# Second layer's bias in the tanh of a two-layer recurrence, eight cores

## The diff under test

The bias of layer 1 (b_ih + b_hh) is no longer put into PSUM by a matmul of a matrix of ones. Two DMAs on ScalarE's queue bring its two parts into SBUF with one output per partition (elements of 4 bytes, 256 for each DMA), GpSimd adds them, and the activation of layer 1 adds the sum as its per-partition bias. As the two halves of the outputs have different biases there, each activation of layer 1 with 98 columns becomes two with 49. The first product of `h_hi` with `ih1` now starts the PSUM group. Layer 0 is as it was.

```diff
+        b_second = sb("b_second", [P, 2, MH])
+        bias_second = sb("bias_second", [P, MH])
...
             split_biases(b_rest, bp_rest)
             pool.wait_ge(s_bias_lo, 2)
+            pool.wait_ge(s_second, 32)
+            link(pool.tensor_tensor(bias_second[:, :], b_second[:, 0, :], b_second[:, 1, :], ALU.add))
             setup(pool.memset(x1b[CH:WROWS, :], 1.0))
...
             act.dma_start(b_rest[:, :], ...).then_inc(s_biases, 16)
+            with nc.allow_non_contiguous_dma(reason="a bias for each of a layer's outputs"):
+                for i, first in enumerate((H, BIASES + H)):
+                    act.dma_start(b_second[:, i, :], biases[0:1, first:first + H].rearrange("o (m p) -> (o p) m", p=P)
+                                  ).then_inc(s_second, 16)
             act.wait_ge(s_trig, 1)
...
-                a.activation(h_hi[l][:, :, to:to + SEG], z, ACT.Tanh, scale=1 / WSCALE).then_inc(hi_ready, 1)
-                if not rough:
-                    a.activation(full, z, ACT.Tanh, scale=1 / WSCALE).then_inc(full_ready, 1)
+                high = h_hi[l][:, :, to:to + SEG]
+                outs = [(high, hi_ready)] if rough else [(high, hi_ready), (full, full_ready)]
+                for of, ready in outs:
+                    if l == 0:
+                        a.activation(of, z, ACT.Tanh, scale=1 / WSCALE).then_inc(ready, 1)
+                        continue
+                    for m in range(MH):
+                        last = a.activation(of[:, m, :], z[:, m, :], ACT.Tanh, bias=bias_second[:, m:m + 1],
+                                            scale=1 / WSCALE)
+                    last.then_inc(ready, 1)
...
-                    shared(z, bias("layer1")[:, ms], every[:, 0:SEG], start=(m == 0))
                     for k in range(KH):
                         for p, h in halves(0)[0:1 if rough else 3]:
-                            shared(z, weight("ih1", p)[:, k * H + m * P:k * H + (m + 1) * P], h[:, k, cols])
+                            shared(z, weight("ih1", p)[:, k * H + m * P:k * H + (m + 1) * P], h[:, k, cols],
+                                   start=(m == 0 and k == 0 and h is h_hi[0] and p == 0))
```

More of the change, by code:

```diff
@@ L321, in tower @@
         s_whi_first = sem("weights_ih0_low_ready")
+        s_second = sem("second_biases_loaded")
         s_wload = [sem(f"weights_loaded{i}") for i in range(3)]
```

## The program it belongs to

```
h = conv1d(x, w_eff)                       # x: (8, 750, 64), kernel of 16 taps, h: (8, 735, 64)
h = h + rnn(layernorm(h))                  # two layers of 256 units, then a 256 -> 64 output layer
h = h + tree_ffn(layernorm(h))             # depth 7, a path per token, gelu(|logit|) as weights

def _rnn_layer(inp, W_ih, W_hh, b_ih, b_hh):
    pre = inp @ W_ih.T + (b_ih + b_hh)
    h = tanh(pre[t] + h @ W_hh.T)          # for t = 0 .. 734, starting from zeros
```

## Where the time went without the edit

| what | value |
|---|---|
| profiled execution, its own time | 136.51 us |
| its span, slowest core (all: 131.8 to 134.8) | 134.8 us |
| PE busy | 110.5 us (82%), 2307 matmuls |
| DVE busy | 93.8 us (70%) |
| ACT busy | 45.8 us (34%), 172 instructions |
| POOL busy | 54.9 us (41%) |
| chain of waits | PE 55%, DVE 11%, DMA 10%, issue 5%, POOL 5%, SPq 5%, ACT 4% |
| matmuls with a bias of layer 1 (`pairs<-every,bias_w`, 128x49) | 82, two in each of 41 turns |

### One profiled run, no edit

The page is one execution under the profiler, slowest core; times in us unless marked ns, Lnnn a source line. Parts: engine busy times, 40 slices in busy tenths (PEclk is TensorE's granted clock), DMA queues, the critical chain, the costliest instruction groups (busy, mean ns, idle before and its releaser), DMA issues.

```text
span 134.8 us, 5640 instructions; the slowest of 8 cores (131.8 to 134.8 us)
## 1 busy us (share of the span) xinstructions
PE 110.5 (82%) x2307; PEld 93.3 (69%) x2307; DVE 93.8 (70%) x300; ACT 45.8 (34%) x172; POOL 54.9 (41%) x177
## 2 busy tenths in 40 slices
PE   5977534299699998898896489999999999999930
PEld 5967513398599898888886376558776777877620
DVE  1478377993268877777745979899399669937660
ACT  3445312556436665564462112260320032010000
POOL 7330239889800000000200677000398548846820
PEclk9999995559959999999999955999999999999996
DMA  3794899999400000000000000000000000000002
GB/s 25 183 284 119 137 182 253 224 228 231 99 15 10 5 5 5 5 5 2 11 11 12 9 4 5 0 0 5 0 0 0 5 5 0 0 7 2 2 5 66
DMA packets 8903, 7.30 MB, mean 54 GB/s; under 512 B 3978, under 2 KB 7466, under 8 KB 8874
## 3 DMA queue, kind: packets, MB, share of 16 engines
q1 hardware_dynamic: 8476, 6.89, 23.9%
q10 hardware_dynamic: 398, 0.01, 0.2%
HBM read 6.59 MB, written 0.20 MB: 50 GB/s over the span
## 4 chain that ended last, share of the span: by engine, by line
PE 55%; DVE 11%; DMA 10%; issue 5%; POOL 5%; SPq 5%; ACT 4%; ACTq 1%; DVEq 0%; POOLq 0%
PE pairs L1297 55%; DMA w_f<-w_dram 7%; DMA b_rest<-biases_dram 3%; SPq L461 2%; DVE w_f L997 1%; DVE weighed L1011 1%; DVE h_lo L766 1%; DVE xt L887 1%; SPq L458 1%; POOL summed L667 1%; SPq L464 1%; ACT h_hi L1207 1%; SPq L456 1%; DVE xb L984 1%; POOL summed L663 1%
## 5 line engine op out<-in xcount | busy, mean ns | idle before, releaser
L1297 PE MATMUL pairs<-h_hi,w_hi 128*128 128x49 f16 x492 | 35.7, 190 | 1.2 <-issue 1.1
L1297 PEld LDWEIGHTS pairs<-h_hi,w_hi 128*128 128x128 f16 x492 | 26.8, 100 | 3.2 <-issue 2.6
L1297 PE MATMUL pairs<-h_hi,w_lo 128*128 128x49 f16 x324 | 26.7, 186 | 0.5 <-issue 0.5
L1207 ACT ACTIVATE h_hi<-pairs 128x98 f16<-128x98 f32 x82 | 19.7, 255 | 21.4 <-PE pairs L1297 21.1
L1297 PE MATMUL pairs<-h_lo,w_hi 128*128 128x49 f16 x324 | 24.1, 186 | 0.5 <-issue 0.2
L766 DVE TENSOR_TENSOR h_lo<-h_f,h_hi 128x98 f16<-128x98 f32 x52 | 13.6, 263 | 13.6 <-ACT h_f L1209 12.7
L1297 PEld LDWEIGHTS pairs<-h_hi,w_lo 128*128 128x128 f16 x324 | 19.1, 97 | 0.7 <-issue 0.7
L1297 PEld LDWEIGHTS pairs<-h_lo,w_hi 128*128 128x128 f16 x324 | 18.4, 97 | 1.2 <-DVE h_lo L766 0.4
L1297 PE MATMUL pairs<-w_p,w_f 128*128 x144 | 19.0, 286 | 0.0
L638 POOL TENSOR_TENSOR rs<-rs,mhalf 128x2 f32<-128x2 f32 x3 | 2.2, 729 | 37.3 <-DVE rs L866 37.3
L1297 PEld LDWEIGHTS pairs<-w_p,w_f 128*128 128x128 f16 x144 | 12.7, 98 | 4.7
(11 more groups left out here) (214 smaller groups left out, 247.2 us busy)
## 6 DMA issues: line engine op xcount, KB each, us to landing
w_f<-w_dram SPq DMA_DIRECT2D x4, 512.0 KB, 10.4
w_f<-w_dram SPq DMA_DIRECT2D x4, 256.0 KB, 11.6
early<-taps_dram SPq DMA_DIRECT2D x2, 256.0 KB, 5.2
early<-weights_dram SPq DMA_DIRECT2D x1, 512.0 KB, 8.1
w_f<-w_dram SPq DMA_DIRECT2D x4, 128.0 KB, 10.2
early<-weights_dram SPq DMA_DIRECT2D x1, 384.0 KB, 7.2
w2t_f<-w_top_dram SPq DMA_DIRECT2D x2, 192.0 KB, 4.2
w_f<-w_dram SPq DMA_DIRECT2D x6, 64.0 KB, 4.3
```

The source lines that it names most:

```text
L1207: a.activation(h_hi[l][:, :, to:to + SEG], z, ACT.Tanh, scale=1 / WSCALE).then_inc(hi_ready, 1)
L1297: return mm(z, w, x, start=start, stop=True, skip_group_check=True)
```

## Forecast, written ahead of the run

TensorE's matmuls and the loop of a layer's states were taken to bound the turns together. Exact turns +1.4, rough turns +0.8, stops and saved matmuls -1.5, loads +0.3 summed to +1.0 us: 139.4 us, between 137.2 and 142.0.

## Timing with the edit

New time over old: 1.0793, so slower.

The changed kernel takes 146.94 us (median of four runs, 146.31 to 147.42) against 137.27 us before (median of four on the same chip): ratio 1.0793, 95% interval 1.0717 to 1.0869. It is slower by some 8%, outside the forecast range of 137.2 to 142.0 us.

A forecast was written before the change was run, and what follows sets the result against it.

The forecast's parts named there:

- the price of the new activation: ScalarE, layer 1's tanh: an activation of 49 columns takes 0.21 us and the next starts 0.11 us later.
- three starts of 0.11 plus 0.21 us: Layer 1's four activations in an exact turn, against 0.40 us before: its full tanh ends 0.12 us later.
- Layer 1's loop: Loop of layer 1's states in exact turns: grows from 1.06 to 1.18 us and becomes longer than TensorE's work.
- +0.05 us in 28 turns, +1.4 us: Exact turns: layer 1's loop at 1.18 us outlasts TensorE's 1.13 us of matmuls, adding 1.4 us in all.
- +0.8 us: Rough turns, where the loop decides: layer 1's high tanh ends 0.06 us later in each of 13 turns.
- The bound: Turns before the change: TensorE's 1.13 us of matmuls and the 1.06 us loop of a layer's states are nearly equal.
- Two matmuls less: TensorE, each turn: removing the two bias matmuls takes away 0.05 us of its work.
- the saving with the stops: TensorE's issue waits: 82 fewer matmuls save part and a longer turn hides in the rest, -1.5 us by estimate.
- The hope that the longer turn hides in the stops of TensorE: TensorE's issue waits, 0.53 us before 128 matmuls, absorb the turns' growth; part of the -1.5 us.
- The loads: At the start: 512 elements of 4 bytes come beside the load the chain waits for, +0.3 us.
- The strongest way to slower: Exact turns: nothing absorbed, layer 0's tanh held up, +0.12 us in 28 turns, 143.5 us; slower by over 2%: chance 0.26.

## Review

### Why the prediction was wrong

**The main cause.** The kernel is 8% slower because layer 1's tanh became four activations with a bias operand in series in every exact turn, 0.89 us in place of 0.40, inside a loop that also has to pass through VectorE and four matmuls. With the bias operand left out of these four activations the kernel took 136.84 us instead of 146.94, and with the operand kept and the activations whole 137.08 us. Everything else in that loop takes 0.66 us, taken from the changed kernel's exact turn (1.55 - 0.89). With this one figure the turns of four other kernels come out too, each with its own activations' time (the first three leave layer 1's bias out or give both halves the same, and serve to measure only):

| activations of layer 1 in an exact turn | their time, us | plus 0.66 | turn measured, us | time of the kernel, us |
|---|---|---|---|---|
| two of 98 columns, no operand (matmuls removed) | 0.40 | 1.06 | 1.07 | 134.37 |
| four of 49, no operand (matmuls removed) | 0.52 | 1.18 | 1.19 | 136.84 |
| two of 98 with the operand (matmuls removed) | 0.58 | 1.24 | 1.24 | 137.08 |
| four of 49 with the operand: the change | 0.89 | 1.55 | 1.55 | 146.94 |
| the same, matmuls put back (another chip) | 0.88 | 1.54 | 1.54 to 1.55 | 147.59 |

In the first row the loop of layer 0, whose activations take the same 0.40 us, is as long as layer 1's.

The cut alone adds 0.12 us and the operand alone 0.18 us (two instructions at 0.09). Together they add 0.49 us, not 0.30, since the operand is paid by each instruction and there are now four. Beside the kernel before, either one alone was hidden by what the removed matmuls saved (ratios 1.0001 and 0.998, with intervals of up to 0.9% to each side); only both together are not.

**The step that failed** is the price of the new activation. The prediction took an activation of 49 columns as 0.21 us with the next starting 0.11 us later, by scaling rows that had no bias operand. Without the operand those figures are right: 0.211 us and 0.10 us. With it they are 0.303 and 0.19 us. The sum had a slip besides: three starts of 0.11 plus 0.21 us end 0.14 us after the 0.40, not 0.12. Layer 1's loop was forecast at 1.18 us, and is 1.55 us; the term "+0.05 us in 28 turns, +1.4 us" measured +7.3 us in the exact turns, and "+0.8 us" in the rough turns +2.1 us (on the slowest cores; by the medians of the eight cores +9.7 and +1.7 us). The Trainium skill, "ScalarE: Activation LUTs", section "What ACT_TABLE_LOAD costs", states that each per-partition pointer operand adds about 93 ns to an activation. This case's traces agree: 346 against 257 ns at 98 columns, 303 against 211 ns at 49.

**The bound was named, the slack was not.** That TensorE and the loop of the states are of nearly one length before the change holds: 1.13 us of matmuls and 1.06 us of loop were forecast, the turn with the matmuls removed is 1.07 us. The 1.13 us was a little long, since three turns before the change took 1.08 us on average with all 42 matmuls (42.60 to 45.85 us). So there was little slack for a loop that grows by 0.49 us. Not all of it came through: the 28 exact turns took 37.75 us before, 1.35 on average with the stops of TensorE and the longer last turns (VectorE's other work stands ahead of `h_lo` there, 0.22 us at 65.18 and 0.40 at 67.99), and 45.02 us after, 1.61 on average, so 0.26 us a turn is the net loss on these cores (0.35 by the medians of the eight), in which the saved matmuls and the swallowed stops are already counted. Against the kernel with the matmuls removed and the activations as before (34.95 us) it is 0.36 us a turn.

**The matmuls.** Two matmuls less were put at 0.05 us a turn, and the saving with the stops at 1.5 us, of which 82 of 128 times 0.5 us make 0.3 and the rest stood on no row. A stop is time in which TensorE waits for nothing that the profile shows. Removed alone, beside the same loads, they save 2.5 us (136.89 to 134.37 us). With the long loop in place they save nothing that shows: putting them back gave 147.59 us on another chip (ratio 1.0846 to the kernel before, against 1.0793), into TensorE time that was idle (0.3 us a turn in the changed kernel). The hope that the longer turn hides in the stops of TensorE held only for small growth. The stops between 27 and 84 us add up to 3.2 us before the change; in one piece with the operand 1.0 us is left of them, in halves without it 0.6, and the time is that of before. In the changed kernel none is left, so all of this was absorbed and the loop's growth was still far larger.

**The loads.** They were put at +0.3 us; added alone to the kernel before they gave a ratio of 0.9961 (0.9915 to 1.0007), so no cost is shown.

**The strongest way to slower** (nothing absorbed, and layer 1's four activations hold up layer 0's tanh) was right in direction and too small (143.5 us): it, too, took the activation at 0.21 us. It blamed layer 0's tanh being held up. That tanh does start later, 0.76 us behind layer 1's where it was 0.31 to 0.38, but the chain of waits in the exact turns runs through layer 1 alone.

**The clock.** In the rough turns the granted clock was 0.50 throughout after (the 1.2 GHz level) and 0.74 in the mean before. With the same activations and the matmuls put back, a rough turn took 0.93 us at that level and 0.86 at full clock (1.00), so it explains under 1 us of the loss. The kernel before had both levels in one trace too, with 0.75 us a turn at 0.50 (26.50 to 29.50 us) and 0.62 at 1.00 (30.20 to 33.31). So at equal clock the rough turn grew by 0.19 and 0.24 us, about what layer 1's one rough tanh grew by (two activations in 0.50 us in place of one in 0.26). Ahead of the rise in the run with the matmuls put back TensorE did the same 18 matmuls in each turn as behind it; why the clock stayed low in the changed kernel is open.

### What to carry to other kernels

Price an instruction from rows that have the same kinds of operands, not only the same shape: a per-partition bias costs each activation 0.09 us, as much as a hundred more columns would (1,024 columns take 1.06 us and 98 take 0.26), and cutting the work in two pays it twice. Where a recurrence's loop through several engines is as long as the busiest engine's work, moving work off that engine into the loop can lose more than it frees: here two matmuls, worth 2.5 us when simply left out, cost 12.6 us once their work stood in the loop (134.37 us without any bias of layer 1, 146.94 with it in the tanh). When two edits come together, test each alone and both: over those 134.37 us the cut alone cost 2.5 us and the operand alone 2.7, and the pair 12.6.

### What the runs showed of the hardware

The step from one activation to the next grew with the operand as well: 0.15 to 0.24 us at 98 columns and 0.10 to 0.19 us at 49, so the cost is not hidden behind the instruction before. "Issue" stops on TensorE (0.53 us before a run of 128 matmuls) vanished when the turns grew: between 41 and 57 us there were three before the change, one over 0.1 us with the matmuls removed (turns of 1.07 us), and none at turns of 1.19 us or more. The longest stop, 1.0 us before the change, stood where the rough turns end (33.64 us); only the changed kernel and the one with its matmuls put back, whose rough turns take 0.9 us, show no stop between 27 and 84 us. It looks as if the supply of instructions had a rate of its own; no run tested that by itself.
